# The chunked state-space stage of a Mamba layer: staged loop, two-matmul decay product, bf16 y

**Profiler page.** One profiled execution on the slowest core, in us unless ns is written; L12 is line 12 of the kernel. 1 busy time (PEld: TensorE's weight loads), 2 busy tenths in 40 slices (PEclk: granted clock), 3 DMA queues, 4 the chain that ended last, 5 costly groups with the idle time before them and its releaser, 6 DMA issues.

```text
span 7069.2 us, 51408 instructions; the slowest of 8 cores (7009.5 to 7069.2 us)
## 1 busy us (share of the span) xinstructions
PE 4480.8 (63%) x19621; PEld 1979.6 (28%) x19944; DVE 1820.1 (26%) x2021; ACT 880.9 (12%) x1000; POOL 329.9 (5%) x229
## 2 busy tenths in 40 slices
PE   3437777677777767899888844334543444343599
PEld 3312333233333323344333311111111111111244
DVE  4421122111112211100355532222232322231211
ACT  2200000000000000011110111212121122211000
POOL 0000000000000000000000000000000000000000
PEclk6568999888999988999988865555555555555799
DMA  1144434555444455434333310010001000004443
GB/s 61 36 47 49 54 50 49 71 61 81 54 54 50 50 68 62 74 74 80 47 53 52 52 26 19 22 34 19 19 19 37 19 19 19 24 26 82 105 132 116
DMA packets 585202, 365.01 MB, mean 52 GB/s; under 512 B 483857, under 2 KB 549778, under 8 KB 576610
## 3 DMA queue, kind: packets, MB, share of 16 engines
q0 software_dynamic: 374096, 187.25, 21.7%
q1 hardware_dynamic: 210866, 174.46, 8.9%
HBM read 472.59 MB, written 76.32 MB: 78 GB/s over the span
## 4 chain that ended last, share of the span: by engine, by line
PE 53%; DMA 19%; DVE 12%; issue 7%; ACT 5%; another core or an unknown queue 2%; SPq 2%; POOL 1%; DVEq 0%; ACTq 0%; POOLq 0%
DMA wupb<-wupT 13%; PE psumAll L1140 13%; PE psumAll L1100 9%; PE psumAll L367 6%; PE psumAll L1019 6%; PE psumAll L400 5%; PE psumAll L777 5%; PE psumAll L784 5%; DVE cacc L420 2%; DMA ygt<-ygs 2%; DMA gscr<-stk 2%; ACT Dq L793 1%; DVE P L889 1%; DVE y L825 1%
## 5 line engine op out<-in xcount | busy, mean ns | idle before, releaser
L1100 PE MATMUL psumAll<-xnTb,wupb 128*128 128x512 bf16 x4015 | 936.0, 391 | 636.5 <-DMA wupb<-wupT 631.6
L1140 PE MATMUL psumAll<-wd,h 128*128 128x512 bf16 x4011 | 893.4, 380 | 29.7 <-DVE h L1120 25.1
L1100 PEld LDWEIGHTS psumAll<-xnTb,wupb 128*128 128x128 bf16 x4096 | 403.0, 100 | 1169.4 <-issue 734.3
L400 PE MATMUL psumAll<-xnTb,wx 128*128 128x512 bf16 x2133 | 560.7, 428 | 121.3 <-DVE xbcin L409 117.6
L777 PE MATMUL psumAll<-arow,ones 1*128 1x512 bf16 x768 | 467.2, 608 | 161.1 <-ACT Dq L793 81.0
L1019 PE MATMUL psumAll<-wo,ygc 128*128 128x512 bf16 x2007 | 442.0, 380 | 151.6 <-DVE wo L979 149.5
L1140 PEld LDWEIGHTS psumAll<-wd,h 128*128 128x128 bf16 x4096 | 394.7, 98 | 511.9 <-issue 47.5
L1120 DVE TENSOR_TENSOR h<-h,srow 128x1024 bf16<-128x1024 bf16 x128 | 88.6, 692 | 1496.3 <-ACT h L1113 1496.3
L367 PE MATMUL psumAll<-wz,xnTb 128*128 128x512 bf16 x2007 | 442.4, 380 | 24.8 <-DMA wz<-winT 22.7
L1113 ACT ACTIVATE h<-psumAll,bupc_s 128x512 bf16<-128x512 f32 x256 | 175.9, 687 | 2232.8 <-PE psumAll L1100 2217.7
L1161 DVE SCALAR_TENSOR_TENSOR acc<-psumAll,acc 128x512 bf16<-128x512 f32 x448 | 309.8, 691 | 480.5 <-PE psumAll L1140 471.1
(11 more groups left out here) (146 smaller groups left out, 3054.6 us busy)
## 6 DMA issues: line engine op xcount, KB each, us to landing
wd<-wdT POOLq DMA_DIRECT2D x16, 4096.0 KB, 28.4
wupb<-wupT POOLq DMA_DIRECT2D x128, 512.0 KB, 7.9
wx<-winT POOLq DMA_DIRECT2D x34, 512.0 KB, 6.5
xt<-x SPq DMA_DIRECT2D x16, 1024.0 KB
wz<-winT POOLq DMA_DIRECT2D x8, 2048.0 KB, 16.9
zs<-z SPq DMA_DIRECT2D x128, 128.0 KB
xts<-xt SPq DMA_DIRECT2D x32, 512.0 KB
zc<-zs SPq DMA_DIRECT2D x16, 1024.0 KB
```

What stands on the lines that cost most here:

```text
L400: last = e.matmul(pb[bi][:, :], wb[:, :].rearrange("p (k c) -> p k c", k=KT)[:, k], self.xnTb[:, :].rearrange("p (k t) -> p k t", k=KT)[:, ...
L1100: last = e.matmul(pb[bi][:, :], wb[:, :].rearrange("p (k c) -> p k c", k=KT)[:, k], self.xnTb[:, :].rearrange("p (k t) -> p k t", k=KT)[:, ...
L1140: last = e.matmul(pb[bi][:, :], h16[:, j * HT + lt * 128: j * HT + (lt + 1) * 128], wd16[:, :].rearrange("p (j d) -> p j d", j=8)[:, j, ds ...
```

**Old kernel.**

| | before |
|---|---|
| time, median of 4 runs | 7177.3 us (7064.35 to 7321.92) |
| profiled execution, its own time | 7070.9 us |
| its span, slowest core | 7069.2 us |
| spans of the 8 cores | 7009.5 to 7069.2 us |
| PE, DVE, ACT, POOL busy | 4480.8, 1820.1, 880.9, 329.9 us |
| 4500 to 5000 us (phaseB): PE, DVE, ACT busy | 233.0, 143.9, 100.2 us of 500 |
| 4500 to 5000 us: granted TensorE clock | 0.51 |

**Computes.**

```python
x = x + mamba(layernorm(x)) + moe_ffn(layernorm(x))
# inside mamba: H=2048, I=4096, N=128, 64 heads of 64
A_cum = jnp.cumsum(Ac, axis=-1)
L = jnp.exp(segsum(Ac))                 # exp(a_l - a_s), lower triangle
Y_diag = jnp.einsum('bcln,bcsn,bhcls,bcshp->bclhp', Cc, Bc, L, Xc)
decay_states = jnp.exp(A_cum[..., -1:] - A_cum)
states = jnp.einsum('bcln,bhcl,bclhp->bchpn', Bc, decay_states, Xc)
...
Y_off = jnp.einsum('bcln,bchpn,bhcl->bclhp', Cc, prev_states, jnp.exp(A_cum))
y = (Y_diag + Y_off).reshape(b, l, HEADS, P)
y = y + x.reshape(b, l, HEADS, P) * D[None, None, :, None]
yf = yf * jax.lax.rsqrt(jnp.mean(yf * yf, axis=-1, keepdims=True) + EPS)
yf = yf * jax.nn.silu(z.astype(jnp.float32))
```

**Patch.** The loop body is cut into stages: A (cumulative sum, small tables, row stores), C (transposes of x and their products), B (decay matrices and y) and D (state update, scaling, store). They are emitted as A(0), C(0), then for k = 1 to 15: A(k), B(k-1), C(k), D(k-1), then B(15), D(15). More tiles have two buffers (zc, Gm, dtds, gbc, asplit, btok), Mq has four, the output stage `ygs` has one instead of two. The decay product has two matmuls per bank: the row `a` is loaded into one partition of a tile that holds `negHE` too, and stacked with ones on the other side. y is kept in bf16. The product with Gm is a tensor_tensor without the min with 1. The transposes of yg use banks 2 and 3 instead of 0 and 1.

```diff
-        y32 = self.sb("y32", [128, I4], F32, pbs)
+        y32 = self.sb("y32", [128, I4], BF16, pbs)
...
-        ygstage = [self.sb(f"ygs{b}", [128, 1024], BF16, pbs) for b in range(2)]
+        ygs0 = self.sb("ygs0", [128, 1024], BF16, pbs)
+        ygstage = [ygs0, ygs0]
+        r_ygs0 = em.res("ygs0")
+        r_ygst = [r_ygs0, r_ygs0]
...
+        def decay_half(c, half):
...
+                if qq == 0:
+                    h0 = half * 32
+                    em.op("dve", lambda e, h0=h0, l1=l1, asplit=asplit:
+                          e.tensor_copy(l1[0:32, :],
+                                        asplit[h0:h0 + 32, 0:CH]),
+                          reads=[r_asp], writes=[r_l1], dbg=f"dlA{c}_{half}")
...
+                em.op("sp", lambda e, c=c, q=q, rb1=rb1: e.dma_start(
+                    rb1[32:33, :],
+                    self.acr_h[c, 0, q * 16 * CH:(q + 1) * 16 * CH]
+                    .unsqueeze(0)),
+                    reads=[self.r_acr[c]], writes=[r_rb1], dma=True,
+                    dbg=f"ar0_{c}_{q}")
+                em.op("sp", lambda e, c=c, q=q, rb1=rb1: e.dma_start(
+                    rb1[96:97, :],
...
-                                for i in range(3):
-                                    last = e.matmul(
-                                        pb[bk][:, :], self.ones16[0:1, 0:128],
-                                        arow3[:, i * 2048:(i + 1) * 2048][:, cs],
-                                        start=(i == 0), stop=False)
...
-                                    last = e.matmul(
-                                        pb[bk][:, :], lhs,
-                                        negHE[:, (q % 2) * 2048:][:, cs],
-                                        start=False, stop=(i == 2))
...
+                            e.matmul(pb[bk][:, :], l1[:, :], rb1[:, cs],
+                                     start=True, stop=False)
+                            return e.matmul(pb[bk][:, :], l2[:, :],
+                                            rb2[:, cs],
+                                            start=False, stop=True)
...
-                    em.op("dve", lambda e, mb=mb: e.scalar_tensor_tensor(
-                        mb[:, :].rearrange("p (h l) -> p h l", h=16),
-                        mb[:, :].rearrange("p (h l) -> p h l", h=16),
-                        1.0,
-                        Gm[:, :].unsqueeze(1).broadcast_to([128, 16, CH]),
-                        ALU.min, ALU.mult),
...
+                em.op("dve", lambda e, mb=mb, P=P: e.tensor_tensor(
+                    mb[:, :].rearrange("p (h l) -> p h l", h=16),
+                    mb[:, :].rearrange("p (h l) -> p h l", h=16),
+                    Gmb[P][:, :].unsqueeze(1).broadcast_to([128, 16, CH]),
+                    ALU.mult),
...
+        stageA(0)
+        stageC(0)
+        for k in range(1, nch):
+            stageA(k)
+            stageB(k - 1)
+            stageC(k)
+            stageD(k - 1)
+        stageB(nch - 1)
+        stageD(nch - 1)
```

More of the change, by code:

```diff
@@ L536, in phaseB, with dup @@
         rcc = self.r_cconst
[L538 to L547, removed]
+        def dup(mk, n=2):
+            return [mk(i) for i in range(n)]
+        xtc = dup(lambda i: self.sb(f"xtc{i}", [128, 32 * CH], BF16, pbs))
+        r_xtc = dup(lambda i: em.res(f"xtc{i}"))
+        zcb = dup(lambda i: self.sb(f"zc{i}", [128, I4], BF16, pbs))
+        r_zcb = dup(lambda i: em.res(f"zc{i}"))
+        Xcb = dup(lambda i: self.sb(f"Xc{i}", [128, I4], BF16, pbs))
+        r_Xcb = dup(lambda i: em.res(f"Xc{i}"))
+        Xdb = dup(lambda i: self.sb(f"Xd{i}", [128, I4], BF16, pbs))
+        r_Xdb = dup(lambda i: em.res(f"Xd{i}"))
+        XDs = self.sb("XD", [128, I4], BF16, pbs)
+        XDb = [XDs, XDs]
+        r_XDs = em.res("XD")
+        r_XDb = [r_XDs, r_XDs]
         P32 = self.sb("P32", [128, I4], F32, pbs)
@@ L550, in phaseB @@
         r_P32, r_P16 = em.res(), em.res()
-        y32 = self.sb("y32", [128, I4], F32, pbs)
+        y32 = self.sb("y32", [128, I4], BF16, pbs)
         r_y32 = em.res()
[L553 to L566, removed]
+        yg16b = dup(lambda i: self.sb(f"yg16{i}", [128, I4], BF16, pbs))
+        r_ygb = dup(lambda i: em.res(f"yg{i}"))
@@ new lines, in phaseB @@
+        Dq = dup(lambda i: self.sb(f"Dq{i}", [128, 16 * CH], F32, pbs))
+        r_Dq = dup(lambda i: em.res(f"Dq{i}"))
+        Mq = dup(lambda i: self.sb(f"Mq{i}", [128, 16 * CH], BF16, pbs), 4)
+        r_Mq = dup(lambda i: em.res(f"Mq{i}"), 4)
+        dl1 = dup(lambda i: self.sb(f"dl1_{i}", [128, CH], BF16, pbs), 4)
+        r_dl1 = dup(lambda i: em.res(f"dl1_{i}"), 4)
+        dl2 = dup(lambda i: self.sb(f"dl2_{i}", [64, CH], BF16, pbs), 4)
+        r_dl2 = dup(lambda i: em.res(f"dl2_{i}"), 4)
@@ new lines, in phaseB @@
+        dr1 = dup(lambda i: self.sb(f"dr1_{i}", [128, 16 * CH], BF16, pbs))
+        r_dr1 = dup(lambda i: em.res(f"dr1_{i}"))
+        dr2 = dup(lambda i: self.sb(f"dr2_{i}", [64, 16 * CH], BF16, pbs))
+        r_dr2 = dup(lambda i: em.res(f"dr2_{i}"))
+        Gmb = dup(lambda i: self.sb(f"Gm{i}", [128, CH], BF16, pbs))
+        r_Gmb = dup(lambda i: em.res(f"Gm{i}"))
+        stkb = dup(lambda i: self.sb(f"stk{i}", [128, CH], F32, pbs))
+        r_stkb = dup(lambda i: em.res(f"stk{i}"))
+        atokb = dup(lambda i: self.sb(f"atok{i}", [128, NH], F32, pbs))
@@ new lines, in phaseB @@
+        dstokb = dup(lambda i: self.sb(f"dstok{i}", [128, NH], BF16, pbs))
+        eatokb = dup(lambda i: self.sb(f"eatok{i}", [128, NH], F32, pbs))
+        r_atokb = dup(lambda i: em.res(f"atok{i}"))
+        r_dstokb = dup(lambda i: em.res(f"dst{i}"))
+        r_eatokb = dup(lambda i: em.res(f"eat{i}"))
+        dtdsb = dup(lambda i: self.sb(f"dtds{i}", [128, NH], BF16, pbs))
+        r_dtdsb = dup(lambda i: em.res(f"dtds{i}"))
+        gbcb = dup(lambda i: self.sb(f"gbc{i}", [128, NH], F32, pbs))
@@ L567, in phaseB @@
+        r_gbcb = dup(lambda i: em.res(f"gbc{i}"))
+        asplitb = dup(lambda i: self.sb(f"asplit{i}", [NH, 3 * CH], BF16, pbs))
+        r_aspb = dup(lambda i: em.res(f"asplit{i}"))
         rres = self.sb("rres", [NH, CH], F32, pbs)
         r_rres = em.res("rres")
[L569 to L580, removed]
         onesf = self.sb("onesf", [NH, CH], F32, pbs)
@@ L584, in phaseB @@
         r_dfull = em.res("dfull")
-        ygstage = [self.sb(f"ygs{b}", [128, 1024], BF16, pbs) for b in range(2)]
[L586 to L590, removed]
+        ygs0 = self.sb("ygs0", [128, 1024], BF16, pbs)
+        ygstage = [ygs0, ygs0]
+        r_ygs0 = em.res("ygs0")
+        r_ygst = [r_ygs0, r_ygs0]
+        btokb = dup(lambda i: self.sb(f"btok{i}", [128, NS], BF16, pbs))
+        r_btokb = dup(lambda i: em.res(f"btok{i}"))
         self.gscr_h = self.dint("gscr", [NCH, NH], F32)
@@ L600, in phaseB @@
         em.op("dve", lambda e: e.memset(P16[:, :], 0.0), writes=[r_P16])
+        for i in range(4):
+            em.op("dve", lambda e, i=i: e.memset(dl1[i][:, :], 1.0),
+                  writes=[r_dl1[i]])
+            em.op("dve", lambda e, i=i: e.memset(dl2[i][:, :], 1.0),
+                  writes=[r_dl2[i]])
+        for i in range(2):
+            em.op("dve", lambda e, i=i: e.memset(dr1[i][:, :], 0.0),
+                  writes=[r_dr1[i]])
+            em.op("dve", lambda e, i=i: e.memset(dr2[i][:, :], 0.0),
+                  writes=[r_dr2[i]])
+            em.op("pool", lambda e, i=i: e.dma_start(
+                dr1[i][0:32, :], self.negHE_h[:, i * 2048:(i + 1) * 2048]),
+                writes=[r_dr1[i]], dma=True)
+            em.op("pool", lambda e, i=i: e.dma_start(
+                dr1[i][64:96, :], self.negHE_h[:, i * 2048:(i + 1) * 2048]),
+                writes=[r_dr1[i]], dma=True)
+            em.op("pool", lambda e, i=i: e.dma_start(
+                dr2[i][0:32, :], self.negHE_h[:, i * 2048:(i + 1) * 2048]),
+                writes=[r_dr2[i]], dma=True)
         em.op("pool", lambda e: e.dma_start(
@@ L608, in phaseB, with stageA @@
             reads=self.r_xts, writes=[r_xtc[0]], dma=True, dbg="ldx0")
[L610 to L623, removed]
+        def stageA(c):
+            P = c % 2
+            stk, r_stk = stkb[P], r_stkb[P]
+            atok, dstok, eatok = atokb[P], dstokb[P], eatokb[P]
+            r_atok, r_dstok, r_eatok = r_atokb[P], r_dstokb[P], r_eatokb[P]
+            asplit, r_asp = asplitb[P], r_aspb[P]
             if c + 1 < NCH:
-                em.op("sp", lambda e, c=c, bi=bi: e.dma_start(
-                    xtc[1 - bi][:, :].rearrange("p (j t) -> p j t", j=32),
+                em.op("sp", lambda e, c=c, P=P: e.dma_start(
+                    xtc[1 - P][:, :].rearrange("p (j t) -> p j t", j=32),
                     self.xts_h[c + 1].rearrange("(j p) t -> p j t", j=32)),
-                    reads=self.r_xts, writes=[r_xtc[1 - bi]], dma=True,
+                    reads=self.r_xts, writes=[r_xtc[1 - P]], dma=True,
                     dbg=f"ldx{c+1}")
-            em.op("sp", lambda e, c=c: e.dma_start(
```

(137 more changed lines are left out.)

71 lines of the change are left out of this document (23 added, 48 removed).

**After the run.** Faster: a run takes 3.8% less time than it did.

| | before | changed |
|---|---|---|
| time, median | 7078.63 us (10 runs, 7042.46 to 7321.92) | 6841.6 us (7 runs, 6762.8 to 7386.02) |
| ratio to before | | 0.9617, 95% interval 0.9567 to 0.9666 |
| profiled execution, its own time | 7070.9 us | 6912.2 us |

The account below looks back on a forecast made before the run. A serial chain between PE and ACT at the low TensorE clock binds the state-space stage, no engine full. 32.1 us less and 10.5 more a chunk, 346 us in all, take 7177 to 6831; forecast 6800 us, range 6650 to 6920.

Parts of the forecast that it names:

- The main cause: Decay product in the state-space stage: 2 matmuls a bank instead of 6, saving 14.3 us a half, 28.6 us a chunk.
- the 0.45 us a matmul: Decay product: 26.2 us a half less four evictions of 1.17 us leaves 21.5 us for 48 matmuls, 0.45 us each.
- The single ygs buffer: Output stage: with one ygs buffer every eviction waits until the store before it (3.3 us) has landed, about 6.5 us a chunk.
- The dl copies: DVE, second half: the copies stand behind the ev2 addition and PE needs them, costing about 3 us.
- quicker Gm product: L801 becomes a plain bf16 product, saving 1.15 us a half, 2.3 us a chunk.
- scaling of the bf16 y: Scaling of yg: keeping y in bf16 gives about 1.2 us more.
- The staged order: C and A moved earlier hide little, as engines and SP queue run in order; 1 us lost for C's last group.
- The reason that the prediction gave: gscr write (7.99 us) and read back precede the exponential of gbc, which stands ahead of stage B's evictions on ACT.
- The sum: State-space chunk: 32.1 us less and 10.5 us more, 21.6 us saved a chunk.
- the wrong multiplier: State-space stage: 16 chunks, each saving 21.6 us, make 346 us in all.
- The warned-of loss: Two row loads of a quarter wait for each other, 8 us each: 7530 us; slower by over 2% had chance 0.02.

**Why the prediction was right, and where it was off.**

The forecast was 6800 us in a range of 6650 to 6920; 6841.6 us was measured, with a ratio of 0.9617 (0.9567 to 0.9666). It expected 346 us from the state-space stage; the traces show 300 us (2328.0 to 2027.8 us, mean of the cores).

**The main cause held.** The prediction laid the gain on the decay product: two matmuls a PSUM bank in place of six, in a stage where PE and ACT wait for each other and so every matmul lies on the path. That is the main cause of the 300 us: with this part alone put into the kernel before, the stage took 2077.9 us, 250 us less. The size was a little off: 14.3 us a half chunk were forecast, and 13.2 were measured on core 4 (27.22 to 14.05 us).

**The step that missed there is the 0.45 us a matmul.** It was taken from the old product, by dividing a stretch by 48, and kept for the new one. The old one's successive matmuls, of 1 and 32 rows, start 0.43 us apart, the new one's, of 128 and 64 rows, 0.53 us. With both at 128 rows they were back at 0.43 us, and the stage took 39 to 55 us less than the changed kernel's. The Trainium skill, in "TensorEngine Tiling (Array Packing)", Key Properties, says that changing the tiling mode drains TensorE. The three spacings agree with it, if 64 rows run in another mode than 128, and 1 and 32 rows in one; the traces don't show the mode. The stretch also ran up to the start of the last eviction and so held three whole ones, where the prediction took off four; with three it would have found 0.47 us.

And it held a wait that is no matmul. Between the two quarters of a half PE waited for the row load, as the kernel before has one tile for it:

```profile
4965.74 2.15 DMA arow<-acr
...
4968.02 0.58 PE psumAll L777
```

From the start of the eviction between them to the next matmul the median of all cores was 2.33 us before and is 1.38 us now, with two pairs of row tiles. An estimate from these rows: 32 matmuls less at 0.43 us save 13.7 us a half, 16 that start 0.1 us further apart give 1.7 back, and the load saves 0.95, together 13.0 of the 13.2 us. So about 1.9 us a chunk of the gain counted for the shorter product belong to the row tiles.

**The single ygs buffer was priced too high.** The forecast was 6.5 us a chunk for evictions that wait for the store before them. On core 4's chunk the stretch from the start of the first store to the issue of the next x load went from 9.3 us (4875.16 to 4884.43) to 12.0 us (4937.51 to 4949.54), so 2.7 us. Over ten chunks of all cores the median from the first yg transposition to the issue of the zc load was 11.7 us before and 15.1 us after, so 3.4 us, and 11.7 us in the kernel with the new decay product alone, which keeps both buffers. The step took a landing of 3.3 us on top of what was there, but the old stores already followed each other 2.6 us apart.

**The dl copies held, in the place that was named.** Forecast about 3 us a chunk; PE waits 3.6 us for them at the second half (y matmuls end at 4992.2, the decay product starts at 4995.91). The quicker Gm product (2.3 forecast, 2.1 measured) and the scaling of the bf16 y (1.2 forecast without a row to show it, 1.1 measured: 2353 to 1286 ns) held too.

**The staged order: the size nearly right, the sign wrong.** The forecast was that it hides little and costs 1 us a chunk. With the changed kernel put back into chunk-by-chunk order the stage took 2079.2 us, 35 to 51 us more than in the two traces of the changed kernel, so the order saves 3 to 4 us a chunk. What it hides is small and local. Chunk by chunk, the first dl copies of a chunk stand behind the last products of x on DVE, and 17.9 us pass from the first x transposition to the first decay matmul in place of 13.8 us before. That 4.1 us is a cost of the new decay product that the prediction left out, and the staged order takes it away again: there the x work costs 13.8 us between the last addition of y and the first of the state. The two errors nearly cancel: on core 4, 26.3, 2.1 and 1.1 us less and 2.7 and 3.6 us more make 23.2 less, the chunk fell by 22.0 us (145.2 to 123.2), and so only 1.2 us are left over for the order.

The reason that the prediction gave for the order hiding little was that the gscr write, its read back and the exponential of gbc stand ahead of the evictions. They are a true cost but not the reason. In two more kernels this head was freed: the exponential moved to the head of the state update and the row loads of the first two quarters to the end of the x work. The chunk fell by 18.6 us in the staged order (to 106.1) and by 18.8 us chunk by chunk (to 109.7, with the gscr write behind the row loads as well), and the order stayed worth 3.6 us. And in the changed kernel the first decay matmul waits for the row loads on the SP queue, which start when the gscr write has landed; the exponential ends 1.1 us before it.

**The sum and the count.** On core 4's chunk the sum came out at 22.0 us where 21.6 were forecast. That is luck in part: the product 2.3 us short, ygs 3.8 us too dear. Over all cores the chunk fell by 19.7 us. And 16 was the wrong multiplier: the first yg transposition comes 20.7 us later after the input projection (166.4 to 187.1 us), and only 14 distances shrink by 19.7 us (276 us). The delay is the order's: chunk by chunk the changed kernel had 157.4 us there, since in the staged order A and C of chunk 1 run before D of chunk 0. The last distance, where nothing is left to prepare, fell from about 139 to 95 us, and with it the total comes to 300.

**The warned-of loss did not come.** The prediction named row loads that wait for each other at 8 us each as the way to a slower kernel. In the chain of a chunk two such loads show, of 3.42 and 1.47 us, and only at the head of the chunk.

What stays open: the chunks of the changed kernel differ by up to 4 us between cores (122.9 to 126.7 us), before they differed by 1.1 us. On cores 6 and 7 PE waits 288 and 291 us for row loads between 4450 and 6000 us, on cores 2 and 4 243 and 246. A slow issue of the zc load went with it on core 6 in one trace and not in the other. What sets it isn't known.

**What to carry to other kernels.**

Where engines hand one tile to and fro through one PSUM buffer, every instruction in the round lies on the path, though no engine is full: fewer matmuls in the round are worth about their start-to-start distance (here 0.43 us each), and that distance has to be taken from a pair of the same shapes, not from a stretch that holds other waits. Before a loop is staged for overlap, follow what stands at the head of each in-order stream. Here a write to HBM and its read back, with row loads behind them on the SP queue and a small exponential behind them on ACT, cost 18 us a chunk in either order, more than four times what the staging brought. In the staged order it was the row loads that held PE; which of the two moves is worth how much was not measured. Issue what the next engine needs before what has to wait for a trip through HBM, and put an operation that waits for such a trip next to its consumer.

**What the runs showed of the hardware.**

Matmuls of 512 columns that alternate between 128 and 64 rows start 0.53 us apart at the low clock (0.51 to 0.52 granted, 1.2 GHz); with 128 rows each 0.43 us; and those of 1 and 32 rows in the kernel before 0.43 us as well. Padding with zeros, 64 rows more in each second matmul, made the product faster, by 2.4 to 3.0 us a chunk of 32 such matmuls. The granted clock hardly moved: 0.51 in the stage before, 0.52 after, on core 4, though PE's busy time fell from 924 us in 2102 us to 584 in 1840:

```profile
4298.00:6400.00 2102.00, 924.13 (x3617) 366.73 (x3646) 607.59 (x506) 412.55 (x387) 104.89 (x29) 0.51 0.09 23
```

```profile
4300.00:6140.00 1840.00, 584.46 (x2741) 240.88 (x2786) 549.15 (x583) 437.67 (x407) 108.70 (x31) 0.52 0.10 25
```

The two rows are the windows of the kernel before and of the changed one: span, busy us of PE, weight loads, DVE, ACT and GpSimd, granted clock, DMA share and GB/s. PE was 44% busy and is 32% busy now; no engine was full in either.
